# The last output projection by token tile, and the last block's norm, rounding and turning by tile and half

## What was changed

In the second causal attention (stage g) the first five units of the output projection stay; the last three go by token tile: tile 0 of units 5, 6, 7, then tile 1. VectorE no longer adds the second half's two tiles at the end of the attention. The last block does that, tile by tile: add, statistics, mean and variance, norm, maximum, inverse root and scales of tile 0, then the same of tile 1. The scaling, ScalarE's rounding, the turns (each half in its own bank) and the copy go by halves of the row. Gate matmuls wait for the half they read. Tile 1 is turned between the gate and up parts of job 1, not ahead of it. Two weight buffers are allocated ahead of the whole-number tiles. Shortened diff:

```diff
-        def dve_moments():
+        def dve_moments(tiles=range(TT)):
...
+        def pe_unit_tile(u, k, stationary, banks, t, last):
+
+            high_w, low_w = unit_pair(u)
+            pe.wait_ge(*s.unit_split.at(u + 1))
+            o, ts = psum[:, banks[t], :], slice(t * P, (t + 1) * P)
+            for r in range(2):
+                at = slice(r * BANK, (r + 1) * BANK)
+                high, low, _ = stationary[k + r]
+                pe.matmul(o, high[:, ts], high_w[:, at], start=k + r == 0, stop=False)
+                pe.matmul(o, high[:, ts], low_w[:, at], start=False, stop=False)
+                done = pe.matmul(o, low[:, ts], high_w[:, at], start=False, stop=last and r == 1)
+            if t == TT - 1:
+                done.then_inc(*s.unit_read.up())
+            elif last:
+                done.then_inc(*s.row_made.up())
...
-        def dve_output(nth, u0, per, ahead, upto, banks):
+        def dve_output(nth, u0, per, ahead, upto, banks, leave=False):
...
-                if u % per == per - 1:
+                if u % per == per - 1 and not (leave and u == 2 * per - 1):
...
-                pe_linear(oT, u_o, 2, (0, 1, 2, 3), True)
+                if name == "d":
+                    pe_linear(oT, u_o, 2, (0, 1, 2, 3), True)
+                else:
+
+                    pe_linear(oT, u_o, 1, (0, 1))
+                    o_ready = [(high, low, None) for high, low, _ in oT]
+                    pe_unit(u_o + 4, 0, o_ready, (2, 3), False)
+                    for t in range(TT):
+                        for u in range(5, 8):
+                            pe_unit_tile(u_o + u, u % 4 * 2, o_ready, (2, 3), t, u == 7)
...
+            gate_up.append(sb(phase, "gate_up2", [P, 2, 4 * KT * P], BF16))
+            down = sb(phase, "down", [P, FT, D], BF16)
             ints = sb(phase, "ints_h", [P, TT, D], BF16)
             intsT = sb(phase, "intsT_h", [P, KT, T], BF16)
             act_scale = sb(phase, "act_scale", [P, 8, TT])
-            gate_up.append(sb(phase, "gate_up2", [P, 2, 4 * KT * P], BF16))
-            down = sb(phase, "down", [P, FT, D], BF16)
...
+            def turn_bank(t, half):
+
+                bank = 7 - half if t else 1 + half
+                return psum[:, bank, 0:2 * P].bitcast(BF16).rearrange("p (k n) -> p k n", n=P)
...
-                    bank = psum[:, 1 + 6 * t, :].bitcast(BF16)
-                    pe.wait_ge(*ffn.ints_set.at(t + 1))
-                    for k in range(KT):
-                        done = pe.transpose(bank[:, k * P:(k + 1) * P], ints[:, t, k * P:(k + 1) * P], ident_b[:])
-                    done.then_inc(*ffn.turned.up())
-
-                def gate_and_up(n):
+                    for half in range(2):
+                        pe.wait_ge(*ffn.ints_set.at(2 * t + half + 1))
+                        for k in range(4):
+                            at = slice((4 * half + k) * P, (4 * half + k + 1) * P)
+                            done = pe.transpose(turn_bank(t, half)[:, k, :], ints[:, t, at], ident_b[:])
+                        done.then_inc(*ffn.turned.up())
+
+                def gate_and_up(n, between=None):
...
-                    if i == 0:
-                        pe.wait_ge(*ffn.intsT_set.at(t + 1))
...
                     for which, bank in ((0, gate_bank), (1, up_bank)):
+                        if n == 1 and which:
+                            between()
+                            pe.wait_ge(*s.x_added.at(before + 2))
                         for k in range(KT):
+                            if i == 0 and which == 0 and k % 4 == 0:
+                                pe.wait_ge(*ffn.intsT_set.at(2 * t + k // 4 + 1))
...
                 turn_rows(0)
                 gate_and_up(0)
-                turn_rows(1)
-                for n in range(1, len(jobs)):
+                gate_and_up(1, lambda: turn_rows(1))
+                for n in range(2, len(jobs)):
...
-                act_deviation(6)
                 for t in range(TT):
-                    act.wait_ge(*ffn.x_rounded.at(t + 1))
-                    act.activation(ints[:, t, :], xn[:, t, :], ACT.Copy, bias=-ROUND).then_inc(*ffn.ints_set.up())
-                    act.wait_ge(*ffn.turned.at(t + 1))
...
+                    act.wait_ge(*ffn.row_variance.at(t + 1))
+                    act.activation(tiny[:, 1, t:t + 1], tiny[:, 0, t:t + 1], ACT.Sqrt).then_inc(*ffn.row_deviation.up())
+                    for half in range(2):
+                        at = slice(half * BANK, (half + 1) * BANK)
+                        act.wait_ge(*ffn.x_rounded.at(2 * t + half + 1))
+                        act.activation(ints[:, t, at], xn[:, t, at], ACT.Copy, bias=-ROUND).then_inc(*ffn.ints_set.up())
+                    for half in range(2):
+                        act.wait_ge(*ffn.turned.at(2 * t + half + 1))
+                        act.activation(intsT[:, 4 * half:4 * half + 4, t * P:(t + 1) * P], turn_bank(t, half),
+                                       ACT.Copy).then_inc(*ffn.intsT_set.up())
...
-                dve_moments()
-                dve_variance(1e-5 * 1e-6, 1.0 + 1e-6)
-                dve.wait_ge(*ffn.gain_in.at(16))
                 for t in range(TT):
...
+                    if t == 0:
+                        dve.wait_ge(*s.row_made.at(4))
+                    else:
+                        dve.wait_ge(*s.unit_read.at(WO_B + 8))
+                    dve_add_to_x(1, t, 2 + t)
+                    dve_moments([t])
+                    dve.wait_ge(*s.small.now())
+                    dve.tensor_scalar(variance, moments[:, t, 1:2], 1.0 + 1e-6, 1e-5 * 1e-6, ALU.mult,
+                                      ALU.add).then_inc(*ffn.row_variance.up())
...
-                    dve.tensor_scalar(xn[:, t, :], xn[:, t, :], factor, ROUND, ALU.mult,
-                                      ALU.add).then_inc(*ffn.x_rounded.up())
+                    for half in range(2):
+                        at = slice(half * BANK, (half + 1) * BANK)
+                        dve.tensor_scalar(xn[:, t, at], xn[:, t, at], factor, ROUND, ALU.mult,
+                                          ALU.add).then_inc(*ffn.x_rounded.up())
...
-                sp.wait_ge(*s.x_added.at(before))
+                sp.wait_ge(*s.x_added.at(before + 2))
                 sp_chunk(2)
```

More of the change, by code:

```diff
@@ L50 @@
     q_panel_in upper_set products_read sums_read inverted normed shifted o_high_set o_split""".split()
-FFN = """gain_in scales_turned scales_copied scales_sent scales_in chunk_in0 chunk_in1 chunk_in2 down_in x_rounded
+FFN = """gain_in scales_turned scales_copied scales_sent scales_in chunk_in0 chunk_in1 chunk_in2 down_in row_variance row_deviation x_rounded
     ints_set turned intsT_set made gate_scaled gate_bent up_scaled mixed hid_rounded hid_set hid_turned
@@ L168, in begin @@
             act.activation(ident_b[:], ident[:], ACT.Copy).then_inc(*s.ident_b_set.up())
-        def dve_moments():
+        def dve_moments(tiles=range(TT)):
             dve.wait_ge(*s.small.now())
-            for t in range(TT):
+            for t in tiles:
                 done = dve.bn_aggr(moments[:, t, :], stats[:, t].rearrange("p h s -> p (h s)"))
@@ L1664, in vector_program @@
                     low_set(n)
-                dve_output(2 if name == "d" else 4, u_o, KT // 2, ahead, upto, (0, 1, 2, 3))
+                dve_output(2 if name == "d" else 4, u_o, KT // 2, ahead, upto, (0, 1, 2, 3), name == "g")
             def gpsimd_program():
@@ L2381, in settle_hidden @@
                         act.activation(hid_i[t][:, at], hid[:, t, at], ACT.Copy, bias=-ROUND).then_inc(*ffn.hid_set.up())
-                act_deviation(6)
                 for t in range(TT):
-                    act.wait_ge(*ffn.x_rounded.at(t + 1))
-                    act.activation(ints[:, t, :], xn[:, t, :], ACT.Copy, bias=-ROUND).then_inc(*ffn.ints_set.up())
-                    act.wait_ge(*ffn.turned.at(t + 1))
-                    act.activation(intsT[:, :, t * P:(t + 1) * P],
-                                   psum[:, 1 + 6 * t, :].bitcast(BF16).rearrange("p (k n) -> p k n", n=P),
-                                   ACT.Copy).then_inc(*ffn.intsT_set.up())
+                    act.wait_ge(*ffn.row_variance.at(t + 1))
[8 more added lines that the diff above has]
+                                       ACT.Copy).then_inc(*ffn.intsT_set.up())
                 for n in range(len(jobs)):
@@ L2452, in finish_rows @@
                         dve.tensor_tensor(x[:, t, at], xn[:, t, at], x[:, t, at], ALU.add).then_inc(*ffn.out_set.up())
-                dve_moments()
-                dve_variance(1e-5 * 1e-6, 1.0 + 1e-6)
-                dve.wait_ge(*ffn.gain_in.at(16))
                 for t in range(TT):
                     most, sc, factor, inv = (z[:, t:t + 1] for z in (largest, x_scale, x_factor, x_inverse))
+                    variance, deviation, root, w = (tiny[:, i, t:t + 1] for i in range(4))
+                    if t == 0:
[7 more added lines that the diff above has]
```

(25 more changed lines are left out.)

## The computation

```python
x = x + attn(_layernorm(x), Wq, Wk, Wv, Wo)     # causal, 32 heads of 32; its last step:
#   ctx = ctx.transpose(0, 2, 1, 3).reshape(b, s, D_OUT)
#   return ctx @ Wo
x = x + ffn(_layernorm(x), rmsnorm_weight, Wg, Wu, Wd)
#   x = x * rsqrt(mean(x * x) + EPS) * rmsnorm_weight
#   q, s = _quant_act(x)         s = max|row| / 127, q = round(x / s)
#   gate, up = (q @ Wgq.T) * s * wsg.T, (q @ Wuq.T) * s * wsu.T
#   h = silu(gate) * up
#   q2, s2 = _quant_act(h)
#   out = (q2 @ Wdq.T) * s2 * wsd.T
```

## The kernel as it stood

| | |
|---|---|
| median of 3 runs | 2008.74 us (2005.05 to 2013.07) |
| profiled execution, its own time | 2009.56 us |
| its span in the profile | 2008.2 us |
| TensorE busy | 1860.0 us, 93% |
| VectorE busy | 1282.0 us, 64% |
| ScalarE busy | 959.9 us, 48% |
| stretch 1900.00 to 1924.20 us (output projection) | TensorE busy 24.20 of 24.20, clock 0.93 |
| stretch 1924.20 to 1934.50 us (norm, rounding, turning) | TensorE busy 1.04 of 10.30, VectorE 9.57, clock 0.64 |
| stretch 1934.50 to 1939.60 us (first job) | TensorE busy 5.09 of 5.10, clock 0.72 |
| stretch 1939.60 to 1967.70 us (most other jobs) | TensorE busy 28.10 of 28.10, clock 1.00 |

### Profiler output for the unedited kernel

One profiled execution on the slowest core, in us unless ns is written; L12 is line 12 of the kernel. 1 busy time (PEld: TensorE's weight loads), 2 busy tenths in 40 slices (PEclk: granted clock), 3 DMA queues, 4 the chain that ended last, 5 costly groups with the idle time before them and its releaser, 6 DMA issues.

```text
span 2008.2 us, 28607 instructions
## 1 busy us (share of the span) xinstructions
PE 1860.0 (93%) x11468; PEld 1349.1 (67%) x11468; DVE 1282.0 (64%) x1504; ACT 959.9 (48%) x1431; POOL 520.6 (26%) x243
## 2 busy tenths in 40 slices
PE   6899999999998999999998987989999999979888
PEld 6899999999997877777787865523333333367543
DVE  4566666665453567887656775757777776156765
ACT  4311133333321777767774351046777667734421
POOL 4100022323200003313100000046777777600000
PEclk9999999999999999999999999979999999988989
DMA  6555688877545568978424526623432321037033
GB/s 239 190 158 169 187 275 230 301 195 247 181 130 145 184 152 225 254 176 212 131 75 146 169 73 153 170 59 83 90 90 67 85 69 33 17 104 276 2 153 124
DMA packets 183939, 302.19 MB, mean 150 GB/s; under 512 B 44077, under 2 KB 117857, under 8 KB 175841
## 3 DMA queue, kind: packets, MB, share of 16 engines
q1 hardware_dynamic: 183809, 300.38, 51.7%
HBM read 232.56 MB, written 64.54 MB: 148 GB/s over the span
## 4 chain that ended last, share of the span: by engine, by line
PE 76%; DVE 14%; ACT 4%; issue 3%; DMA 2%; SPq 1%; POOL 0%; ACTq 0%; DVEq 0%
PE psum L703 11%; PE psum L1915 8%; PE psum L1932 6%; PE psum L684 4%; PE psum L686 4%; PE psum L685 4%; PE psum L671 4%; PE psum L1948 3%; PE psum L302 3%; DVE top L2106 3%; PE psum L304 3%; PE psum L303 3%; PE psum L1896 3%; PE psum L1129 3%; PE psum L1114 2%
## 5 line engine op out<-in xcount | busy, mean ns | idle before, releaser
L2106 DVE TENSOR_REDUCE top<-psum 128x4 f32<-128x2048 f32 (+1 forms) x146 | 294.1, 2026 | 102.4 <-PE psum L1896 102.2
L2031 ACT ACTIVATE probs_f<-psum 128x512 f32<-128x512 f32 x512 | 278.5, 594 | 141.3 <-PE psum L1915 129.1
L2176 POOL TENSOR_TENSOR added<-probs_f 128x1024 f32<-128x1024 f32 x126 | 299.1, 2375 | 171.4 <-ACT probs_f L2031 123.7
L878 DVE TENSOR_REDUCE top<-psum 128x2 f32<-128x512 f32 x272 | 184.8, 690 | 160.3 <-PE psum L671 160.1
L1187 DVE TENSOR_TENSOR probs_low<-probs,probs_high 128x1024 fp32r<-128x1024 f32 x136 | 198.0, 1458 | 127.7 <-ACT probs L1149 127.4
L1915 PE MATMUL psum<-q_rows,k_rows 97*128 97x512 f32 x512 | 197.8, 462 | 2.4 <-DMA q_rows<-t_high 1.7
L1915 PEld LDWEIGHTS psum<-q_rows,k_rows 97*128 97x128 f32 x512 | 80.9, 191 | 173.4 <-ACT probs_f L2031 159.1
L684 PE MATMUL psum<-c_high,w_high 128*128 128x256 f32 (+1 forms) x672 | 190.7, 284 | 2.7 <-DVE c_low L841 2.7
L685 PE MATMUL psum<-c_low,w_high 128*128 128x256 f32 (+1 forms) x672 | 190.4, 283 | 0.0
L686 PE MATMUL psum<-c_high,w_low 128*128 128x256 f32 (+1 forms) x672 | 190.4, 283 | 0.0
L1148 ACT ACTIVATE probs_high<-psum 128x1024 fp32r<-128x1024 f32 x136 | 139.5, 1026 | 84.6 <-PE psum L1116 79.5
(11 more groups left out here) (406 smaller groups left out, 3699.9 us busy)
## 6 DMA issues: line engine op xcount, KB each, us to landing
staged<-in_ctxT_dram SPq DMA_DIRECT2D x32, 512.0 KB, 5.5
wf_rows<-in_ffn_w_dram SPq DMA_DIRECT2D x32, 512.0 KB, 6.3
k_four<-k_high SPq DMA_DIRECT2D x128, 128.0 KB, 3.3
wf_rows_c<-in_ffn_w_dram SPq DMA_DIRECT2D x26, 512.0 KB, 4.3
wf_turned_c<-in_ffn_t_dram SPq DMA_DIRECT2D x24, 512.0 KB, 8.1
panel<-in_wo_dram SPq DMA_DIRECT2D x10, 1024.0 KB, 5.9
gate_up<-q_dram SPq DMA_DIRECT2D x10, 1024.0 KB, 7.7
xnT_ab<-in_ffn_t_dram SPq DMA_DIRECT2D x18, 512.0 KB, 6.3
```

What stands on the lines that cost most here:

```text
L878: dve.tensor_reduce(top0[:, r0:r0 + 2, n], psum[:, bank, :].rearrange("p (i n) -> p i n", i=2), AX_X, ALU.max).then_inc(*b.bank_read.up())
L2031: act.activation(probs[:, n % 6, half * BANK:(half + 1) * BANK], psum[:, half, :], ACT.Exp, scale=scale).then_inc(*f.exped.up())
L2106: dve.tensor_reduce(top1[:, first:end, t, chunk], psum[:, MAXIMA + first:MAXIMA + end, :], AX_X, ALU.max).then_inc(*f.max_read.up())
L2176: pool.tensor_tensor(added[pair % 4][:], probs[:, n % 6, :], probs[:, (n + 1) % 6, :], ALU.add).then_inc(*f.added.up())
```

## Expected

TensorE was taken to bound the kernel (93% busy), but to stand still for a serial chain before the gate. Terms of 2.8, 1.4 and 1.7 us made 5.9: 2008.7 - 5.9 = 2002.8 us, between 1998.5 and 2007.5.

## On the chip

Change in run time: -0.46%.

| | before | changed |
|---|---|---|
| median of 9 runs each | 2005.05 us (1999.54 to 2013.07) | 1998.96 us (1993.57 to 2002.19) |
| ratio of the times, 95% interval | | 0.9954 (0.9936 to 0.9972) |
| profiled execution / its span | 2009.56 / 2008.2 us | 1999.98 / 1998.7 us |
| last output-projection matmul to first gate matmul | 1923.81 to 1934.51: 10.70 us | 1920.36 to 1925.12: 4.76 us |
| first gate matmul to last eviction of the jobs | to 1967.62: 33.11 us | to 1959.30: 34.18 us |

The kernel became faster by 6.1 us between the medians. In the traces the stretch from the last output-projection matmul to the end is 184.39 - 178.34 = 6.05 us shorter; the remaining 3.45 us between the two spans lie ahead of that matmul, where the work is the same but for the order of the last three units.

A forecast was written before the change was run, and what follows sets the result against it.

The forecast's parts named there:

- The chain starts earlier, 2.8 us: Before the gate: with three units by tile, 18 matmuls of tile 1 follow tile 0's sum, not 6; 2.8 us earlier.
- The last unit's split weights: End of the output projection: weights split just in time, by estimate, so little of the 2.8 us is lost.
- Tile 1's add and statistics leave the chain, 1.4 us: VectorE before the gate: tile 1's add and statistics no longer precede tile 0's norm; chain 1.4 us shorter.
- Scaling, rounding, turning and copying overlap by halves of the row, 1.7 us: From the start of tile 0's scaling to the gate: 4.1 us become an estimated 2.4, so 1.7 us go.
- Tile 1's rounded values are ready just in time: Behind job 1's gate half: values estimated at 1934.8 us, TensorE's call at 1935.3; nothing lost, little to spare.
- Everything moves forward unchanged: From the gate to the kernel's end: all work keeps its length and only starts earlier, with nothing further gained or lost.
- the low pace there: First 16 gate matmuls take 5.00 us, next 128 only 27.64; a shorter idle stretch may leave less; counted as nothing.
- The loads of chunk 2 and of the down weights: They wait for the last add, about 2.7 us later; if they set the stage's pace, the kernel ends at 2011.4 us.

## Review

### Why the prediction was right on the chain and wrong in a step

**What made the kernel faster.** TensorE stood still between the last matmul of the output projection and the first gate matmul, waiting for a serial chain on VectorE and ScalarE; the change shortens this stretch from 10.70 to 4.76 us, 5.94 us. With all three of its parts undone together the stretch was 10.51 us and the kernel as slow as before, ratio 1.0011 (0.999 to 1.0032). This is the main cause, and shown.

**The chain starts earlier, 2.8 us: right.** The forecast counted 12 matmuls of 0.23 us. Three units by token tile instead of one put 12 more matmuls behind tile 0's sum. Measured: 2.81 us between the traces, 2.80 us with only the last unit put back to going by token tile. The last unit's split weights came in time, as forecast: TensorE's matmuls run on at a step of 0.23 us.

**Tile 1's add and statistics leave the chain, 1.4 us: about right in size, but not a term of its own.** The traces differ by 1.58 us there, the time from tile 0's sum to its scaling. With both tiles added ahead of tile 0's norm, though, the stretch grew by 4.22 us, since VectorE also waits 2.79 us for tile 1's last matmul. The three parts are not three separate gains: taken away singly they cost 2.80, 4.22 and 1.54 us, 8.56 in sum, while together they are worth 5.94.

**Scaling, rounding, turning and copying overlap by halves of the row, 1.7 us: a little too much.** Measured 1.55 us, and 1.54 us with whole rows put back alone.

**Tile 1's rounded values are ready just in time: right that nothing is lost, wrong in the margin.** The forecast had 0.5 us to spare: values 6.2 us after the first gate matmul, TensorE's call for them 6.7 us after it. In the changed kernel ScalarE ended the rounding at 1930.93 (1929.78 + 1.15) and TensorE came to it at 1932.75, 1.8 us later. The values came after 5.8 us, 0.4 sooner than forecast; the call came after 7.6, 0.9 later, because the first 24 gate matmuls ran slowly. With 13 matmuls without use put into TensorE's wait ahead of the turns, which kept its clock at full speed, TensorE came early and waited 0.22 us ahead of the first half, the wait that the forecast named.

**"Everything moves forward unchanged", from the first gate matmul to the end: this step failed.** The forecast counted nothing for the clock behind the first gate matmul, and thought at most of less of the low pace there after a shorter idle stretch. There was more of it: the clock rose 5.0 us into the gate instead of 2.8, and the 144 matmuls of the gate and up jobs took 33.70 us instead of 32.64. That is 1.06 us lost. The first half of the down projection, 1.15 us shorter, made up for it: behind the same 12.06 us of work as before its clock rose earlier, 3.1 us into its 44 matmuls instead of 5.4 (11.51 us instead of 12.66). So from the first gate matmul to the end the time came out unchanged within 0.1 us, but as a loss and a gain that cancel, neither of which the forecast had: that part of its sum was luck. Neither is shown to follow from the length of the gap: with all parts undone, and TensorE waiting 7.88 us, about as before (8.06), the first 24 gate matmuls took 7.72 us. The two go together, though: in the three traces in which these 24 took 7.72 to 7.84 us, the 44 took 11.47 to 11.53; in the other four traces the 44 took 12.63 to 12.94 us, behind 24 that took 5.34 (clock kept up), 6.98 and 7.29 us, or, in the kernel before, some 6.7 (5.00 for 16, an estimate of 1.7 for 8 more at 0.216). What sets the moment at which the clock rises stays open. Whether it can be steered was not tried beyond keeping TensorE busy. The Trainium skill, "TensorE: Matmul & The Clock Gate", Part 1, says that the throttled state is the default and that activity releases it. The traces agree: 0.50 after idling, 1.00 in the course of the gate matmuls, and 1.00 all through the gap when 13 matmuls were put into it.

**The loads of chunk 2 and of the down weights**, the way to the slower side, cost nothing: they were issued 2.5 us later relative to the last matmul (1924.04 after 1920.36; before, 1924.97 after 1923.81), and the 120 later gate matmuls ran without a gap in 25.91 us, 0.216 us each.

**The total: the chain's size was right, the size of the whole was not.** From the last output-projection matmul to the end 6.05 us are gone, against 5.9 forecast; the medians differ by 6.1. But the forecast took its 5.9 us from a median of 2008.7 us, of three runs, and over nine runs the kernel before has 2005.05. That made 2002.8 us, 3.8 us above the 1998.96 measured. The interval of the ratio, 0.9936 to 0.9972, puts the gain at 5.6 to 12.8 us: the chain's 6.05 us lies at its lower end, and its middle, 9.2 us or 0.46%, is some 3 us more than the forecast's 0.29%. These 3 us are not shown to come from the change. Between the two profiles 3.45 us lie ahead of the changed work, but over seven traces, in which the work up to there is the same but for the order of the last units, the last output-projection matmul started anywhere between 1913.42 and 1923.81 us, so no two of them can show that as a gain of the change. The granted clock goes with such differences: it was 0.964 over the whole span of the kernel before and 0.968 in the changed kernel's; its mean was 0.9694 over the changed kernel's nine executions and 0.9675 over the twelve with all three parts undone. Inside either set 0.001 of clock goes with 1.5 to 1.6 us, so of the 10.7 us between their mean times (1998.1 and 2008.9) some 3 go with the clock, an estimate. Whether the change or chance set the clock is not shown.

### What to carry to other kernels

Between two stages, look for the row tile that finishes first and let its whole chain run before the other tile is even touched; reordering the producer (2.8 us here) is worth nothing unless the consumer's work on the other tile is deferred with it (with both adds first the order by tile left 8.98 us of the 10.51 that stood with all undone, and the half rows alone explain those 1.5 us). Measure such a change in the trace, from a fixed instruction ahead of it to the first one that waits for it: parts of 1.5 and 2.8 us agreed there to 0.01 us between two ways of taking them, while nine executions of the kernel before spread over 13.5 us. When a gap of TensorE shrinks, count the matmuls' clock behind it separately, and to the end of the kernel: here 1.06 us were lost in the gate and up matmuls and 1.15 us won again in the next ones.

### What the runs showed of the hardware

The granted clock fell to half (1.2 GHz) while TensorE waited between the output projection and the gate: at 1923.28 in the changed kernel, 0.45 us ahead of its next work, and at 1927.09 in the one before, 5.2 us ahead. How far into the next matmuls it stayed there did not go with the length of the wait: 2.8 us after 8.06 us of waiting, 5.0 us after 2.98 us, and again 24 matmuls in 7.72 us after 7.88 us of waiting with all parts undone. Thirteen matmuls without use, 2.98 us, put into the wait kept the clock at 1.00 and made the 24 gate matmuls 2.45 us shorter, of which 1.76 us remained at the end of the jobs and 0.6 us at the end of the span. At full clock a 512-column gate matmul in bf16 stepped at 0.216 us, and one of the output projection in f32 at 0.234 us (19.68 us for 84).
